# Moving the store and the wrap of the third tile's rows from SyncE's queue to ScalarE's in a recommender tower

## Chip, cores and metric

The kernel runs as one program on the 8 cores of one Trainium2 chip. Every core takes 256 of the 2048 samples and shares nothing with the others. The metric is device time in microseconds of the slowest core.

## What is computed

The reference, cut to what matters:

```python
e = stack([tbl_f[ids[:, f]] for f in range(39)], axis=1)      # (2048, 39, 16)
h = e
for i in range(3):                                            # 128 outputs each
    Wr = W[i].reshape(39, h.shape[1], 128)
    out = relu(einsum('bfd,bgd,fgs->bsd', e, h, Wr) + b[i][None, :, None])
    h, direct = (out[:, :64], out[:, 64:]) if i < 2 else (None, out)
    outs.append(direct)
z = concatenate(outs, axis=1).sum(-1)                         # (2048, 256)
t = relu(concatenate([z, dense_ctx], 1) @ W_top1 + b_top1)
y = relu(t @ W_top2 + b_top2) @ W_top3
```

Every layer multiplies each of the 39 embedding rows with each channel of the layer before, and contracts all these products with a weight matrix.

## The kernel before

**Tiles.** A core's 256 samples are cut into nine tiles (numbers 0 to 8): tile 0 and tile 8 hold 16 samples, the others 32. A sample has 16 columns, so a full tile is 512 columns wide and tile 0 is 256.

**How a tile's rows get to the engines.** GpSimd (POOL) fetches the embedding rows with indirect DMAs, 80 in all (L407): five for tile 0, ten each for tiles 1 and 2 at the start, and the others between its own arithmetic, three tiles ahead. The gathered rows lie in SBUF with a sample on a partition. To bring the fields onto the partitions they are stored to a scratch tensor in DRAM, `x_rows` (`store_part`, L391 to L394, two DMAs for each tile, the first of 9 x 128 pieces of 64 bytes, the second of 96), and then the first rows of that scratch are copied behind its last one (`wrap_rows`, L398), so that shifted windows can be read. The wrap waits until both stores have landed. Then SyncE (SP) loads the tile from the scratch: `load_base` (3 DMAs, L449), `load_pairs` (6 DMAs, L455, after the wrap) and `load_wide` (4 DMAs, L461, each a broadcast to 32 partitions of 20 KB). All these loads go through SP's one queue (q1 in the profile). ScalarE (ACT) has a queue of its own (q10), and the indirect DMAs another (q0).

**What the engines do with them.** VectorE (DVE) multiplies the loaded rows with the former layer's output (`products`, L568). ACT rounds most products to a high part (`round_z`, L758), POOL or DVE makes the low part (`make_lo`, L370), and TensorE (PE) contracts high part, low part or whole products with the weights (L648, L636, L659). ACT then applies bias and ReLU (`finish`, L779, L769; `finish2`, L786). The order for tile j is layer 1 of tile j, layer 0 of tile j+1, layer 2 of tile j, so that layer 0 of the next tile lies in the middle of this one. Each engine follows its own list in program order, and waits on semaphores.

**Order around the change.** SP's list for step j (L486 to L502) is: wait for the products of layer 0 of tile j, base and pairs of tile j+1, wide of tile j+1 (in the place of tile j-1), and then the store and the wrap of tile j+2 (L496 to L499), with a wait in between (`wait_stored`, L464). In step 0 the loads of the top layers' weights follow (`load_top`, L467 to L476, seven DMAs, about 1.1 MB, into the buffer in which the raw weights of layers 1 and 2 were). Two tiles are out of this pattern: tile 0 is stored by SP ahead of all, and tile 1 is stored and wrapped by ACT while it waits for layer 0 of tile 0 (L836 to L840). ACT's list for tile 0 then holds the seven roundings of layer 1, with the rest of the third layer's weight roundings between them (L845 to L856), the two roundings of layer 0 of tile 1 (L858, L859), four `finish` steps of layer 1 (L860, L861), and layer 2.

The semaphores that count here: `gathered[j % 3]`, `x_stored[j % 3]` (both stores of a tile) and `x_wrapped` (one count of 16 for each wrap, in the order of the tiles).

Of the kernel before, what the change touches and what calls it, by code (L numbers as in the profile page):

```python
# [43 lines left out]
TILES = len(TILE_ROWS)  # L44
# [4 lines left out]
GATHERS = [-(-FIELDS // n) for n in GATHER_FIELDS]  # L49
# [42 lines left out]


COPY_X_AT, FINISH2_AT = 6, 4

H1_A, H1_B, X_AGAIN, H2_A, H2_B = range(5)
LATE_FINISH = ((("h2", 4),), (("h2", 5),), (("h2", 6), ("h2", 7)), (("h2", 8), ("h1", 0)),
# [109 lines left out]
def store_parts(j):  # L207

    n = GATHER_FIELDS[j]
    parts = [(0, 0, FIELDS // n, n), (FIELDS // n * n, FIELDS // n, 1, FIELDS % n)]  # L210
    return [part for part in parts if part[3]]
# [15 lines left out]
STORES = [len(store_parts(j)) + (0 if j else len(wrap_parts(j))) for j in range(TILES)]  # L227


def build(nc, t):  # L230
    with ExitStack() as ctx:
# [65 lines left out]
        gathered = [sem(f"rows_gathered{i}") for i in range(AHEAD)]  # L297
# [91 lines left out]
        def store_part(eng, j, part):  # L389

            row, g, gathers, fields = part  # L391
            n = fields * TILE_ROWS[j]
            src = rows[0:n, j % AHEAD, g * DIM:(g + gathers) * DIM].rearrange("p (f d) -> p f d", d=DIM)
            return eng.dma_start(dram(j, row, [[DIM, n], [GATHER_FIELDS[j] * COLS[j], gathers], [1, DIM]]), src)  # L394

        def wrap_rows(eng, j):

            eng.dma_start(dram(j, FIELDS, [[1, WRAP * COLS[j]]]),  # L398
                          dram(j, 0, [[1, WRAP * COLS[j]]])).then_inc(x_wrapped, 16)
# [32 lines left out]
        @block.sync  # L432
        def _(sp):
            def store_fields(j):

                if j:
                    sp.wait_ge(gathered[j % AHEAD], 16 * in_slot(j, LATER_GATHERS))
                for part in store_parts(j):
                    if j == 0:
                        wait_first_gathers(sp, part)  # L440
                    store_part(sp, j, part).then_inc(x_stored[j % AHEAD], 16)

            def window(j, row, lead, c0, c1):

                return dram(j, row + c0, [*lead, [1, (c1 - c0) * COLS[j]]])

            def load_base(j):
                for g in range(PAIR_GROUPS):
                    sp.dma_start(x_base[g * FIELDS:(g + 1) * FIELDS, 0:COLS[j]],  # L449
                                 dram(j, 0, [[COLS[j], FIELDS], [1, COLS[j]]])).then_inc(base_loaded, 16)  # L450

            def load_pairs(j):
                for c0, c1, done in ((0, first_pairs(j), first_pairs_loaded), (first_pairs(j), PAIR_CHUNKS, pairs_loaded)):
                    for g in range(PAIR_GROUPS):
                        sp.dma_start(chunks_of(x_pairs, j, c0, c1)[g * FIELDS:(g + 1) * FIELDS],  # L455
                                     window(j, shift(0, g), [[COLS[j], FIELDS]], c0, c1)).then_inc(done, 16)

            def load_wide(j, t0, t1, done):

                for q in range(QUARTERS):  # L460
                    sp.dma_start(wide_of(j, t0, t1)[q * QUARTER:(q + 1) * QUARTER],  # L461
                                 window(j, q * X_SLOTS, [[0, QUARTER]], t0, t1)).then_inc(done, 16)

            def wait_stored(j):  # L464
                sp.wait_ge(x_stored[j % AHEAD], 16 * in_slot(j, STORES))

            def load_top():  # L467
                with nc.allow_non_contiguous_dma(reason="a few hundred words, once"):
                    for dst, src in ((wt3, t["Wt3"].rearrange("(k r) o -> r (k o)", r=P)),
                                     (bt1, t["bt1"].rearrange("(k r) -> r k", r=P)),  # L470
                                     (bt2, t["bt2"].rearrange("(k r) -> r k", r=P))):
                        sp.dma_start(dst[:, :], src).then_inc(top_weights, 16)
                sp.dma_start(wt1, t["Wt1"][0:2 * P, :].rearrange("(k r) s -> r k s", r=P)).then_inc(top_weights, 16)
                sp.dma_start(wt2, t["Wt2"].rearrange("(k r) s -> r k s", r=P)).then_inc(top_weights, 16)
                sp.dma_start(wt1_dense, t["Wt1"][2 * P:2 * P + DENSE, :]).then_inc(top_weights, 16)
                sp.dma_start(dense, t["dense"]).then_inc(top_weights, 16)  # L476

            sp.dma_start(ids_and_starts[:, :, :], t["ids_and_starts"]).then_inc(ids_loaded, 16)

            store_fields(0)  # L480
            wait_stored(0)
            load_base(0)
            load_pairs(0)
            for part, (t0, t1) in enumerate(FIRST_WIDE):
                load_wide(0, t0, t1, first_wide_loaded[part])
            for j in range(LAST):  # L486
                wait_z_made(sp, j, 0)
                if j == 0:
                    wait_stored(1)
                load_base(j + 1)  # L490
                sp.wait_ge(x_wrapped, 16 * (j + 1))
                load_pairs(j + 1)
                if j:
                    wait_z_made(sp, j - 1, 2)
                load_wide(j + 1, 0, X_SLOTS, wide_loaded[(j + 1) % WIDE_RING])
                if j + 2 < TILES:  # L496
                    store_fields(j + 2)
                    wait_stored(j + 2)
                    wrap_rows(sp, j + 2)  # L499
                if j == 0:  # L500
                    wait_weights(sp, (1, 2))
                    load_top()  # L502
            sp.wait_ge(y_copied, 1)
            sp.dma_start(t["out"], y_row[:, :]).then_inc(y_stored, 16)
            sp.wait_ge(y_stored, 16)
# [237 lines left out]
        def _(act):  # L743
# [7 lines left out]
            def round_z(j, layer, u):  # L751

                kind, (_, c0, c1), r = kind_of(layer, u), units(layer)[u], slice(0, P if layer else PAIR_ROWS)
                n, m = unit_no(j, layer, u), slice(0, c1 - c0)
                act.wait_ge(made[kind], n + 1)
                if n >= HI_RING[kind]:
                    act.wait_ge(used[kind], n + 1 - HI_RING[kind])
                nc.scalar.activation(z_hi[kind][r, n % HI_RING[kind], m, 0:COLS[j]],  # L758
                                     z_of(kind, n)[r, m, 0:COLS[j]], ACT.Copy).then_inc(hi_made[kind], 1)
# [22 lines left out]
            def finish2(j):  # L782
                wait_accumulated(act, j, 2)
                if j:
                    act.wait_ge(sums[1], j)
                nc.scalar.activation(direct2[:, 0:COLS[j]], acc2[:, 0:COLS[j]], ACT.Relu, bias=b2[:, :]).then_inc(out2, 1)  # L786

            def weight_hi(layer, u):

                _, c0, c1 = units(layer)[u]  # L790
                r = slice(0, P if layer else PAIR_ROWS)
                full = kind_of(layer, u) == "full"
                nc.scalar.activation((w_full if full else w_hi)[layer][r, weight_slots(layer, c0, c1), :],
                                     w_raw[layer][r, c0:c1, :], ACT.Copy
                                     ).then_inc((w_full_made if full else w_hi_made)[layer], 1)
# [48 lines left out]
            for j in range(TILES):  # L844
                for i, u in enumerate(split_units(1)):  # L845
                    if i == COPY_X_AT and j < LAST:
                        copy_x(j + 1)
                    if i == DIRECT0_AT and j:
                        finish(j, 0, 2 * QUARTERS)
                    if i == FINISH2_AT and j:  # L850
                        finish2(j - 1)
                    round_z(j, 1, u)
                    if w2_owed:
                        weight_hi(2, w2_owed.pop(0))
                while w2_owed:
                    weight_hi(2, w2_owed.pop(0))  # L856
                if j < LAST:
                    for u in split_units(0):  # L858
                        round_z(j + 1, 0, u)  # L859
                for step in range(QUARTERS):  # L860
                    finish(j, 1, step)  # L861
                for i, u in enumerate(split_units(2)):
                    round_z(j, 2, u)
                    for what, step in LATE_FINISH[i]:
                        if what == "h2":
                            finish(j, 1, step)
                        elif j < LAST:
                            finish(j + 1, 0, step)
                        elif step == 0:
                            top1_relu(0)  # L870
# [61 lines left out]
```

## Time and profile before

| | us |
|---|---|
| three runs | 381.25, 383.38, 385.16 |
| median of them | 383.38 |
| the profiled execution | 384.99 |
| its span (core 1, the slowest) | 383.4 |
| next slowest core in it (core 3) | 380.3 |
| fastest core in it (core 6) | 370.2 |
| PE busy on core 1 | 325.6 (85%) |

The profile is of one execution, on its slowest core unless another is named. Times in it run from the span's start. PE, DVE, ACT, POOL and SP are the engines; "SPq" and "ACTq" are the issuing of DMAs by SP and ACT. A line number belongs to the kernel before.

### The profile page before, as it was taken

What the parts mean: (1) busy time and instruction counts of PE and PEld (TensorE: products, weight loads), DVE (VectorE), ACT (ScalarE), POOL (GpSimd) and SP (SyncE); (2) the same over time, 40 slices, a digit from 0 to 9 for tenths busy, and PEclk for the clock granted to TensorE, in tenths of its full rate; (3) what the DMA queues carried; (4) which work ended last, traced back from release to release, by engine and by line L of the source; (5) the groups of instructions that cost most, each with busy time, mean ns of one, the idle gap of its engine ahead of it and who ended that gap; (6) DMA issues with size and microseconds to landing.
All of it is one profiled execution on the core that took longest, in us unless ns stands there. A gap on an engine that the chain in (4) does not pass through costs nothing.

```text
span 383.4 us, 4946 instructions; the slowest of 8 cores (370.2 to 383.4 us)
## 1 busy us (share of the span) xinstructions
PE 325.6 (85%) x1201; PEld 217.9 (57%) x1201; DVE 284.3 (74%) x299; ACT 243.7 (64%) x368; POOL 259.3 (68%) x181
## 2 busy tenths in 40 slices
PE   0065297987499998999999999999998999699997
PEld 0043284854266665666665656665665567468686
DVE  1411386893699979998999898989997997886610
ACT  0610746961499469947985797689758973874821
POOL 4875076889098979897989798766865475655410
PEclk9999998999599999999999999999999999999996
DMA  6765699299838957865495639472923140000000
GB/s 185 199 123 91 134 194 197 20 239 165 182 52 168 206 95 193 182 117 118 91 198 90 138 71 206 82 175 64 207 48 99 46 93 2 0 1 3 0 0 2
DMA packets 22945, 42.89 MB, mean 112 GB/s; under 512 B 15445, under 2 KB 17710, under 8 KB 20818
## 3 DMA queue, kind: packets, MB, share of 16 engines
q1 hardware_dynamic: 17622, 38.33, 47.5%
q10 hardware_dynamic: 2735, 3.58, 3.4%
q0 software_dynamic: 2560, 0.66, 2.8%
q8 instruction: 11, 0.18, 0.2%
q14 instruction: 17, 0.14, 0.1%
HBM read 41.89 MB, written 0.97 MB: 112 GB/s over the span
## 4 chain that ended last, share of the span: by engine, by line
PE 48%; ACT 15%; DMA 13%; issue 11%; SPq 7%; DVE 4%; POOL 1%; ACTq 0%; DVEq 0%; POOLq 0%
PE bank L659 20%; PE bank L648 16%; PE bank L636 9%; ACT bank L779 9%; DMA x_rows<-embedding_rows 5%; DMA x_pairs<-x_rows 5%; ACT z_hi_pool L758 4%; SPq L455 3%; SPq L461 2%; DMA embedding_rows<-in_tables,table_row 2%; ACT z_hi_own L758 2%; DVE z_pool L568 2%; PE bank L695 2%; SPq L449 1%; PE bank L682 1%
## 5 line engine op out<-in xcount | busy, mean ns | idle before, releaser
L370 POOL TENSOR_TENSOR z_lo_pool<-z_pool,z_hi_pool 128x1024 fp32r<-128x1024 f32 (+4 forms) x96 | 182.1, 1904 | 75.3 <-ACT z_hi_pool L758 66.3
L659 PE MATMUL bank<-z_full,w_full 128*128 128x512 f32 (+6 forms) x318 | 135.3, 563 | 0.0
L758 ACT ACTIVATE z_hi_pool<-z_pool 128x1024 fp32r<-128x1024 f32 (+4 forms) x98 | 82.6, 859 | 60.1 <-DVE z_pool L568 55.9
L779 ACT ACTIVATE bank<-bank,b 32x512 f32<-32x512 f32 (+1 forms) x144 | 85.9, 597 | 34.2 <-remote 17.0
L568 DVE TENSOR_TENSOR z_pool<-x_wide,bank 128x1024 f32<-128x1024 f32 (+2 forms) x90 | 83.6, 953 | 22.5 <-ACT bank L779 19.9
L407 POOL DMA_INDIRECT embedding_rows<-in_tables,table_row x80 | 76.7, 958 | 29.6 <-DVE z_lo_pool L370 13.9
L659 PEld LDWEIGHTS bank<-z_full,w_full 128*128 128x128 f32 (+3 forms) x318 | 61.8, 197 | 47.4 <-issue 42.3
L648 PE MATMUL bank<-z_hi_pool,w_hi 128*128 128x512 f32 (+5 forms) x169 | 71.1, 425 | 8.2 <-ACT z_hi_pool L758 7.3
L568 DVE TENSOR_TENSOR z_full<-x_wide,bank 128x1536 f32<-128x1536 f32 (+5 forms) x45 | 70.6, 1569 | 2.2 <-PE bank L659 2.2
L648 PE MATMUL bank<-z_hi_pool,w_lo 128*128 128x512 f32 (+5 forms) x169 | 62.2, 372 | 0.0
L636 PE MATMUL bank<-z_lo_pool,w_hi 128*128 128x512 f32 (+5 forms) x169 | 60.4, 426 | 0.3 <-POOL z_lo_pool L370 0.3
L370 DVE TENSOR_TENSOR z_lo_own<-z_own,z_hi_own 128x1024 fp32r<-128x1024 f32 (+4 forms) x53 | 50.3, 949 | 9.2 <-ACT z_hi_own L758 7.5
L648 PE MATMUL bank<-z_hi_own,w_hi 128*128 128x512 f32 (+3 forms) x88 | 34.7, 397 | 21.7 <-ACT z_hi_own L758 21.7
L758 ACT ACTIVATE z_hi_own<-z_own 128x1024 fp32r<-128x1024 f32 (+4 forms) x53 | 42.6, 803 | 13.0 <-DVE z_own L568 11.8
L568 DVE TENSOR_TENSOR z_own<-x_wide,bank 128x1024 f32<-128x1024 f32 (+2 forms) x45 | 41.3, 917 | 9.6 <-ACT bank L779 7.9
L648 PEld LDWEIGHTS bank<-z_hi_pool,w_hi 128*128 128x128 f32 (+2 forms) x169 | 32.3, 191 | 25.1 <-issue 20.9
L636 PEld LDWEIGHTS bank<-z_lo_pool,w_hi 128*128 128x128 f32 (+2 forms) x169 | 31.2, 189 | 14.8 <-issue 10.6
L648 PEld LDWEIGHTS bank<-z_hi_pool,w_lo 128*128 128x128 f32 (+2 forms) x169 | 32.5, 193 | 7.7 <-issue 3.6
L648 PEld LDWEIGHTS bank<-z_hi_own,w_hi 128*128 128x128 f32 (+1 forms) x88 | 17.1, 195 | 30.3 <-issue 28.1
L648 PE MATMUL bank<-z_hi_own,w_lo 128*128 128x512 f32 (+3 forms) x88 | 33.3, 381 | 0.0
L636 PE MATMUL bank<-z_lo_own,w_hi 128*128 128x512 f32 (+3 forms) x88 | 26.9, 370 | 0.0
L568 DVE TENSOR_TENSOR z_full<-x_pairs,bank 117x1536 f32<-117x1536 f32 (+2 forms) x11 | 15.5, 1408 | 12.1 <-issue 12.1
(38 smaller groups left out, 161.5 us busy)
## 6 DMA issues: line engine op xcount, KB each, us to landing
x_wide<-x_rows SPq DMA_DIRECT2D x28, 640.0 KB
x_pairs<-x_rows SPq DMA_DIRECT2D x21, 390.0 KB
x_pairs<-x_rows SPq DMA_DIRECT2D x21, 156.0 KB
top<-in_W ACTq DMA_DIRECT2D x2, 1280.0 KB
x_base<-x_rows SPq DMA_DIRECT2D x21, 78.0 KB
embedding_rows<-in_tables,table_row POOLq DMA_INDIRECT x80
x_wide<-x_rows SPq DMA_DIRECT2D x4, 320.0 KB
x_pairs<-x_rows SPq DMA_DIRECT2D x6, 195.0 KB
```

Source lines behind the costliest of these rows:

```text
L370: eng.tensor_tensor(lo[r], z_of(kind, n)[r, m, cols], hi[r].bitcast(F32), ALU.subtract).then_inc(lo_made[kind], 1)
L407: pool.indirect_dma_start(out=rows[:, j % AHEAD, g * DIM:(g + 1) * DIM], out_offset=None, in_=t["tables"], in_offset=bass.IndirectOffsetOn ...
L449: sp.dma_start(x_base[g * FIELDS:(g + 1) * FIELDS, 0:COLS[j]], dram(j, 0, [[COLS[j], FIELDS], [1, COLS[j]]])).then_inc(base_loaded, 16)
L455: sp.dma_start(chunks_of(x_pairs, j, c0, c1)[g * FIELDS:(g + 1) * FIELDS], window(j, shift(0, g), [[COLS[j], FIELDS]], c0, c1)).then_inc(d ...
L461: sp.dma_start(wide_of(j, t0, t1)[q * QUARTER:(q + 1) * QUARTER], window(j, q * X_SLOTS, [[0, QUARTER]], t0, t1)).then_inc(done, 16)
L568: nc.vector.tensor_tensor(out, fields, by, ALU.mult).then_inc(made[kind], 1)
L636: ins = nc.tensor.matmul(acc[:, cols], w_of[r, w, :], z[r, c - c0, :], start=False, stop=(final and c == c1 - 1))
L648: nc.tensor.matmul(acc[:, cols], part[layer][r, w, :], z_hi[kind][r, n % HI_RING[kind], c - c0, cols], start=(c == 0 and part is w_hi), st ...
L659: ins = nc.tensor.matmul(acc[:, cols], w_of, z_full[r, n % FULL_RING, c - c0, cols], start=(c == 0), stop=(final and c == c1 - 1))
L695: ins = nc.tensor.matmul(top2_bank[m][:, cols], wt2[:, k, m * P:(m + 1) * P], act1[:, k, cols], start=(k == 0), stop=(k == steps - 1))
L758: nc.scalar.activation(z_hi[kind][r, n % HI_RING[kind], m, 0:COLS[j]], z_of(kind, n)[r, m, 0:COLS[j]], ACT.Copy).then_inc(hi_made[kind], 1)
L779: nc.scalar.activation(h[q * QUARTER:(q + 1) * QUARTER, cols], acc[src, cols], ACT.Relu, bias=bias[src, :]).then_inc(done, 1)
```

## The change

ACT stores tile 2's rows ahead of the fifth rounding of layer 1 of tile 0, and wraps them behind the last rounding of that layer, after a wait for both stores and for the wrap of tile 1. SP leaves store, wait and wrap of tile 2 out of its step 0, and in step 1 waits for the stores of tile 2 before it loads the base of tile 2. Tiles 3 to 8 stay as they were.

```diff
+STORE_TILE2_AT = 4
...
             for j in range(LAST):
                 wait_z_made(sp, j, 0)
-                if j == 0:
-                    wait_stored(1)
+                if j < 2:
+                    wait_stored(j + 1)
                 load_base(j + 1)
                 sp.wait_ge(x_wrapped, 16 * (j + 1))
                 load_pairs(j + 1)
...
-                if j + 2 < TILES:
+                if 0 < j < TILES - 2:
                     store_fields(j + 2)
                     wait_stored(j + 2)
                     wrap_rows(sp, j + 2)
...
                     if i == FINISH2_AT and j:
                         finish2(j - 1)
+                    if i == STORE_TILE2_AT and j == 0:
+                        act.wait_ge(gathered[2], 16 * GATHERS[2])
+                        for part in store_parts(2):
+                            store_part(act, 2, part).then_inc(x_stored[2], 16)
                     round_z(j, 1, u)
...
+                if j == 0:
+                    act.wait_ge(x_stored[2], 16 * STORES[2])
+                    act.wait_ge(x_wrapped, 16)
+                    wrap_rows(act, 2)
                 if j < LAST:
                     for u in split_units(0):
                         round_z(j + 1, 0, u)
```

ACT's list before, in layer 1 of tile 0 (`z_hi_...` are the roundings; those of 117 partitions are layer 0 of tile 1, the `bank` rows are `finish`):

```order
L793 ACTIVATE w_hi<-top 128x256
L758 ACTIVATE z_hi_pool<-z_pool 128x2x256 [waits pool_products_made]
L758 ACTIVATE z_hi_pool<-z_pool 128x256 [waits pool_products_made]
L749 ACTIVATE bank<-x_base 117x512 [waits x_base_loaded]
L758 ACTIVATE z_hi_own<-z_own 128x2x256 [waits own_products_made]
L758 ACTIVATE z_hi_pool<-z_pool 128x256 [waits pool_products_made,pool_products_used]
L758 ACTIVATE z_hi_pool<-z_pool 117x1024 [waits pool_products_made,pool_products_used]
L758 ACTIVATE z_hi_own<-z_own 117x1024 [waits own_products_made]
L779 ACTIVATE bank<-bank,b 32x256 [waits pool_products_used]
```

The same place in the changed kernel, whose lines are one higher (L395 is the store, L399 the wrap):

```order
L794 ACTIVATE w_hi<-top 128x256
L395 DMA x_rows<-embedding_rows 128x9x16 [waits rows_gathered2]
L395 DMA x_rows<-embedding_rows 96x16
L759 ACTIVATE z_hi_pool<-z_pool 128x2x256 [waits pool_products_made]
L759 ACTIVATE z_hi_pool<-z_pool 128x256 [waits pool_products_made]
L750 ACTIVATE bank<-x_base 117x512 [waits x_base_loaded]
L759 ACTIVATE z_hi_own<-z_own 128x2x256 [waits own_products_made]
L759 ACTIVATE z_hi_pool<-z_pool 128x256 [waits pool_products_made,pool_products_used]
L399 DMA x_rows<-x_rows 16x640 [waits x_stored2,x_wrapped]
L759 ACTIVATE z_hi_pool<-z_pool 117x1024 [waits pool_products_made,pool_products_used]
L759 ACTIVATE z_hi_own<-z_own 117x1024 [waits own_products_made]
L780 ACTIVATE bank<-bank,b 32x256 [waits pool_products_used]
```

Two stores came in ahead of a rounding, and the wrap stands ahead of the roundings of layer 0 of tile 1, with its wait for the stores.

SP's list before, from the wide loads of tile 1 to the pairs of tile 2 (`wt`, `bt` and `top` are `load_top`):

```order
L461 DMA x_wide<-x_rows 32x5120 x4
L394 DMA x_rows<-embedding_rows 128x9x16 [waits rows_gathered2]
L394 DMA x_rows<-embedding_rows 96x16
L398 DMA x_rows<-x_rows 16x640 [waits x_stored2]
L472 DMA wt<-in_Wt 128x2x1 [waits w1_full_made,w1_lo_made,w2_full_made,w2_lo_made]
L472 DMA bt<-in_bt 128x4x1
L473 DMA top<-in_Wt 128x2x512
L474 DMA top<-in_Wt 128x4x256
L449 DMA x_base<-x_rows 39x512 [waits full_products_made]
L455 DMA x_pairs<-x_rows 39x1024 [waits x_wrapped]
```

The same stretch of SP's list in the changed kernel:

```order
L462 DMA x_wide<-x_rows 32x5120 x4
L473 DMA wt<-in_Wt 128x2x1 [waits w1_full_made,w1_lo_made,w2_full_made,w2_lo_made]
L473 DMA bt<-in_bt 128x4x1
L474 DMA top<-in_Wt 128x2x512
L475 DMA top<-in_Wt 128x4x256
L450 DMA x_base<-x_rows 39x512 [waits full_products_made,x_stored2]
L456 DMA x_pairs<-x_rows 39x1024 [waits x_wrapped]
```

Store, wait and wrap are gone from between the wide loads of tile 1 and the top weights, and the base of tile 2 has one more wait.

## Rows read from the trace of the kernel before

**Rows 1.** The page, part 4: shares of the span in the chain that ended last

```profile
PE 48%; ACT 15%; DMA 13%; issue 11%; SPq 7%; DVE 4%; POOL 1%; ACTq 0%; DVEq 0%; POOLq 0%
```

**Rows 2.** Stretches: length; PE, PEld, DVE, ACT, POOL busy; PE clock, DMA share, GB/s

```profile
101.00:108.20 7.20, 7.10 (x15) 4.04 (x16) 6.73 (x10) 6.02 (x9) 2.70 (x3) 0.63 0.64 122
...
187.20:224.30 37.10, 36.07 (x124) 22.74 (x123) 34.03 (x32) 28.10 (x38) 32.85 (x22) 1.00 0.62 129
```

**Rows 3.** VectorE's timeline: start, length, instruction; in brackets idle time before it, and releaser

```profile
98.55 1.23 DVE L568 TENSOR_TENSOR z_own<-x_pairs,bank 117x1024 f32<-117x1024 f32 x1 [8.96 <-DMA x_pairs<-x_rows]
```

**Rows 4.** TensorE's timeline around layer 0 of tiles 1, 2 and 4

```profile
57.48 0.47 PE L648 MATMUL bank<-z_hi_pool,w_hi 117*128 117x512 f32 x1 [0.72 <-ACT z_hi_pool L758]
...
67.40 0.28 PE L648 MATMUL bank<-z_hi_pool,w_hi 128*128 128x256 f32 x1
...
101.10 0.77 PE L648 MATMUL bank<-z_hi_own,w_hi 117*128 117x512 f32 x1 [7.38 <-ACT z_hi_own L758]
...
102.94 4.45 PE L659 MATMUL bank<-z_full,w_full 117*128 117x512 f32 x6
...
108.15 0.40 PE L648 MATMUL bank<-z_hi_pool,w_hi 128*128 128x512 f32 x1
...
176.30 0.39 PE L648 MATMUL bank<-z_hi_own,w_hi 117*128 117x512 f32 x1
...
180.71 0.40 PE L648 MATMUL bank<-z_hi_pool,w_hi 128*128 128x512 f32 x1
```

**Rows 5.** SyncE's timeline of DMA issues, 41 to 84 us

```profile
45.60 3.67 SPq L461 DMA_DIRECT2D x_wide<-x_rows  x4
49.36 15.30 SPq L394 DMA_DIRECT2D x_rows<-embedding_rows  x2
70.83 0.57 SPq L398 DMA_DIRECT2D x_rows<-x_rows  x1
71.66 0.40 SPq L472 DMA_DIRECT2D wt<-in_Wt  x1
...
77.72 3.25 SPq L455 DMA_DIRECT2D x_pairs<-x_rows  x6
```

**Rows 6.** ScalarE's timeline, 48 to 64 us

```profile
50.19 0.94 ACT L758 ACTIVATE z_hi_pool<-z_pool 128x512 fp32r<-128x512 f32 x2 [1.75 <-DVE z_pool L568]
...
56.28 1.06 ACT L758 ACTIVATE z_hi_pool<-z_pool 117x1024 fp32r<-117x1024 f32 x1 [2.25 <-DVE z_pool L568]
```

**Rows 7.** ScalarE's own DMA issues for tile 1, on core 1

```profile
26.33 1.04 ACTq L394 DMA_DIRECT2D x_rows<-embedding_rows  x2
31.02 0.54 ACTq L398 DMA_DIRECT2D x_rows<-x_rows  x1
```

**Rows 8.** ScalarE's timeline for the same issues, on core 7

```profile
28.50 1.02 ACTq L394 DMA_DIRECT2D x_rows<-embedding_rows  x2
35.88 0.54 ACTq L398 DMA_DIRECT2D x_rows<-x_rows  x1
```

**Rows 9.** Core 7's queues, packets, MB, share of 16 engines: 32.2 to 33.2 us

```profile
q1 hardware_dynamic: 98, 0.20, 83.5%
q10 hardware_dynamic: 240, 0.01, 17.9%
```

**Rows 10.** Core 7's queues in the same columns: 33.2 to 34.6 us

```profile
q10 hardware_dynamic: 1028, 0.06, 56.2%
q1 hardware_dynamic: 30, 0.05, 14.6%
```

**Rows 11.** Core 1's queues: 49.4 to 57 us, then 57 to 62 us

```profile
q1 hardware_dynamic: 141, 1.36, 97.5%
...
q1 hardware_dynamic: 78, 1.02, 96.3%
q0 software_dynamic: 63, 0.02, 2.6%
```

**Rows 12.** GpSimd's timeline: the first gather of tile 3

```profile
48.87 0.94 POOL L407 DMA_INDIRECT embedding_rows<-in_tables,table_row  x1 [13.87 <-DVE z_lo_pool L370]
```

## The prediction

> **What bounds the kernel now.** I read the page's chain first, then the stretches of the slowest core, then the timelines of DVE, PE, SP and ACT in the first 110 us. The reader is to see three things.
>
> First, PE sets the pace once the pipeline runs: it holds 48% of the chain [rows 1], and in a steady tile it is busy 36.07 of 37.10 us at full clock [rows 2]. So what counts is how long PE stands still before that, and what it then runs at half clock.
>
> Second, one large hole is left. DVE waits 8.96 us, from 89.59 to 98.55, for the second part of tile 2's pairs [rows 3]; through DVE and ACT that becomes 7.38 us of an idle PE up to 101.10 [rows 4]. Behind it the granted clock is 0.63 [rows 2], a mixture of the two levels 1.2 and 2.4 GHz. The block from the own pair of layer 0 to the first matmul of layer 2 takes 108.15 - 101.10 = 7.05 us there, against 180.71 - 176.30 = 4.41 at full clock [rows 4]: 2.64 us more. The hole costs 7.38 + 2.64 = 10.0 us.
>
> Third, why the pairs are late. SP issues the wide loads of tile 1 from 45.60, then the stores of tile 2 at 49.36. The second store is stuck in the issue until 64.7, and the wrap comes at 70.83, when both stores have landed. Only then does SP issue the top weights (71.66) and, 6.1 us of issuing later, the pairs (77.72) [rows 5]. The stores landed late because they stood in q1 behind the wide loads.
>
> **The change, part by part.**
>
> *What SP loses.* 15.3 us of blocked issue, the wait to 70.8 and the wrap. All of that is waiting in front of the pairs of tile 2. The top weights, which wait only for the weight roundings, go into q1 right behind the wide loads, and their 6.1 us of issuing is off the path of the pairs. With a wrap at any time up to 72, its landing by 75.7 (under 3.7 us, the 31.02 - 27.37 = 3.65 that a store took on core 1 [rows 7]), and the 98.55 - 77.72 = 20.8 us that the pairs took with the top weights ahead of them [rows 3, 5], the pairs are there by 96.5.
>
> *What ACT gains.* Two store issues and a wrap issue: 1.04 and 0.54 us [rows 7]. The stores fall into a 1.75 us wait ahead of the fifth rounding [rows 6], so the issues alone cost nothing; the wrap's 0.6 us would fit into the 2.25 us ahead of 56.28 [rows 6]. The new wait is another matter. ACT is free at 56.28 - 2.25 = 54.03, and behind the waiting wrap stand both roundings of layer 0 of tile 1, the four `finish` steps of layer 1, and all of layer 2 of tile 0. PE waits for the roundings, and DVE for the `finish` steps before its first product of layer 2. So the term that decides is when the two stores land; call the time of the wrap T.
>
> *How late T is.* The trace of before has no store on q10 beside a q1 that is full of 20 KB pieces, so I bound it. From below: 49.5 + 3.65 = 53.2, as on core 1 with a half-empty q1 [rows 7]; then T is 54.0 and costs nothing. From above: the 70.83 at which the stores landed in q1 itself, and as much again as the time of the top weights' 6.1 us if these mix with the last pieces: 76.9. The nearest rows are core 7's. There SP had issued all of tile 0's wide loads when ACT stored tile 1 at 28.50, and ACT's wrap came at 35.88, 6.4 us after the issue of the stores ended and not 3.65 [rows 8]. Between 32.2 and 33.2 q1 still kept the engines 83.5% busy and q10 got through 240 pieces, then, in the 1.4 us in which q1 ran out (30 pieces), 1028 [rows 9, 10]. The store has 9 x 128 + 96 = 1248 pieces, 78 for each of 16 DMA engines, so 240 is what three engines hold, and they can be those that q1 had left. The store waited for q1 to run dry. On core 1 the same shows in a smaller transfer: the first gather of tile 3 is issued at 48.87 [rows 12], and from 49.4 to 57 q0 moves nothing while q1 is 97.5% busy; from 57 to 62 q0 moves 63 pieces and q1 78 [rows 11], that is, about one against one. With one against one the 78 pieces of the store per engine would meet q1's 78/16/5 = 1.0 per engine and us, and few would be through before the wide loads end. So T is where q1 has emptied the wide loads: 70.8, and 1 us more, as the small pieces of the top weights now come right behind them. I take T = 71.8.
>
> *What that costs.* The first rounding of layer 0 starts at T + 0.6, PE 1.2 us later (57.48 - 56.28) [rows 4, 6], after standing still since 56.8, so at half clock: four matmuls in 102.94 - 101.10 = 1.84 us [rows 4], and then the block of 7.05 us, of which the clock, back earlier in it, may take off 0.4. Layer 2 starts on PE at T + 0.6 + 1.2 + 1.8 + 6.6 = T + 10.2, where it started at 67.40 [rows 4]: T - 57.2 = 14.6 us later. DVE, which ran up to the hole with little idle time, comes to the second part of the pairs some 14 us later too, near 103; the pairs are there by 96.5, so the hole and its slow clock go: -10.0. The sum is T - 67.2 = +4.6 us. In a steady tile PE waits 1.0 us [rows 2], which the slow stretch had hidden, and a wait of the same size in layer 1 of tile 1 goes as PE falls further behind ACT; I set these against each other. On the profiled execution that is 384.99 + 4.6 = 389.6, on the median of the runs, 1.6 below it, 388.0. Each microsecond of T is one of the total.
>
> The wide loads of tile 2 wait for tile 0's layer 2 and move by the same 14 us; then q1 is empty of pairs, and their first reader is a whole layer after that of the pairs. Tile 3's store goes behind them as before. I cost both at nothing.
>
> A rule speaks for another sharing of the DMA engines. The Trainium skill, "DMA: Bandwidth & Descriptors", section "Queues, rings and completion order", says that each engine goes round the queues that have work and drains a whole packet, typically 9 to 17 descriptors, before it goes on. By that rule the store would need some six turns of 13 pieces and not 78, which at the gathers' pace is an estimate of T = 63 and 379.2 us; the gathers [rows 11] agree with the turns, core 7 [rows 9] speaks against the bundles. As a mechanism of this kernel it is rival B.
>
> **The rivals.**
>
> *A. The stores land at once (faster).* ACT's place is the wait of 2.25 us before 56.28; the price is nothing as long as T is below 55.6. For it: core 1's own 3.65 us for tile 1 [rows 7]. Against it: q1 was not full then, and core 7. Then the hole's 10.0 us go, less 1.0 us of steady waiting, and less what is left of the wait: the pairs could start when the wide loads end, at 70.8, and with 20.8 us be there at 91.6, 2.0 after DVE wants them at 89.59. So -10.0 + 1.0 + 2.0 = -7.0: 376.4.
>
> *B. The store takes turns, many pieces in each (faster, a little).* Nothing moves before 57, when q0's first piece did [rows 11], and all is over when q1 has run dry, at 70.8; I take the middle, T = 63.9, and T - 67.2 = -3.3: 380.1. For it: the gathers do get turns. Against it: in 32.2 to 33.2 on core 7 thirteen engines' worth of pieces did not move.
>
> *C. ACT's queue jams (slower still).* The second store could block in the issue as SP's did for 14.7 us. Against it: on core 7 both went out in 1.02 us into a queue that did not move for 3 us [rows 8]. Or T goes to its upper end, 76.9: 393.1.
>
> Of these A ends on the other side. The point between gain and loss is T = 67.2.
>
> **How the numbers follow.** Forecast, T between 69.5 and 75 (385.7 to 391.2): 0.69. A: 0.12. B: 0.14. C: 0.05. A measurement of this kernel tells about 1%, 3.8 us, from no change; in the forecast that is T above 71.0, to which I give seven tenths of it. Slower by over 1%: 0.69 x 0.7 + 0.05 = 0.53. Within 1%: 0.69 x 0.3 = 0.21, and most of B, 0.09: 0.30. Faster: A and the rest of B, 0.05: 0.17. The range, 378 to 392, holds the forecast and most of B, and leaves out A and most of C.
>
> **What would show it.** Right: after the change ACT stands still from 54 to near 71.8 ahead of the wrap, released by the store; layer 2 of tile 0 starts on PE near 82; DVE waits no more for pairs of tile 2; q10's pieces move where q1 runs out. Wrong: an ACT wait that ends before 67, or a wrap below 56; a wait of DVE on the pairs of tile 2 that is still there, which would add to the loss; or a PE that makes up the 14 us by other ways than the hole.

## The result, and the profile after

The changed kernel takes 391.46 us (median of 10 runs, 389.35 to 395.35), the kernel before 383.4 (10 runs, 381.25 to 386.5): 1.0198 times as long, with a 95% interval of 1.016 to 1.0236. The profiled execution of the changed kernel took 390.4 us, its span is 388.8, again on core 1. The forecast was 388.0: the median lies inside the forecast range of 378 to 392, 0.5 below its upper end. In some executions the cores of one die show a lower granted clock and the time is longer (405.73 and 401.92 us among those of the kernel before beside e1 to e4); medians of the kernel before and ratios with an interval leave these out.

ACT's timeline on core 1 from the stores to the `finish` steps of layer 1, beside [rows 6]:

```profile
48.45 0.38 ACTq L395 DMA_DIRECT2D x_rows<-embedding_rows  x1
...
48.87 11.89 ACTq L395 DMA_DIRECT2D x_rows<-embedding_rows  x1
60.86 0.94 ACT L759 ACTIVATE z_hi_pool<-z_pool 128x512 fp32r<-128x512 f32 x2 [11.61 <-issue]
...
64.28 0.42 ACT L759 ACTIVATE z_hi_pool<-z_pool 128x256 fp32r<-128x256 f32 x1 [1.34 <-issue]
70.98 0.50 ACTq L399 DMA_DIRECT2D x_rows<-x_rows  x1
71.63 1.06 ACT L759 ACTIVATE z_hi_pool<-z_pool 117x1024 fp32r<-117x1024 f32 x1 [6.94 <-DMA x_rows<-embedding_rows]
```

ACT stops twice. The second store (96 pieces) is stuck in its issue for 11.89 us, which holds up the fifth rounding of layer 1; the experiments call this the jam. Then the wrap waits for both stores, up to 70.98. That is T, the time of the wrap; the forecast took 71.8.

TensorE on the same core, beside [rows 4]: the two stops, the start of layer 2 of tile 0 (79.86), a short stop in layer 1 of tile 1, then layer 0 of tile 2 (106.39) and layer 2 of tile 1 (111.73):

```profile
61.63 0.55 PE L649 MATMUL bank<-z_hi_pool,w_hi 128*128 128x256 f32 x1 [8.43 <-ACT z_hi_pool L759]
...
72.83 0.47 PE L649 MATMUL bank<-z_hi_pool,w_hi 117*128 117x512 f32 x1 [4.41 <-ACT z_hi_pool L759]
...
79.86 0.28 PE L649 MATMUL bank<-z_hi_pool,w_hi 128*128 128x256 f32 x1
...
90.23 0.69 PE L649 MATMUL bank<-z_hi_pool,w_hi 128*128 128x512 f32 x1 [1.09 <-ACT z_hi_pool L759]
...
106.39 0.40 PE L649 MATMUL bank<-z_hi_pool,w_hi 117*128 117x512 f32 x1
...
111.73 0.40 PE L649 MATMUL bank<-z_hi_pool,w_hi 128*128 128x512 f32 x1
```

The hole before layer 0 of tile 2 is gone. VectorE reads the second part of tile 2's pairs, for which it waited 8.96 us [rows 3], without any wait:

```profile
101.31 1.22 DVE L569 TENSOR_TENSOR z_own<-x_pairs,bank 117x1024 f32<-117x1024 f32 x1
```

The stretches of core 1, stage by stage (columns as in [rows 2]). First before: layer 1 of tile 0; layer 0 of tile 1; layer 2 of tile 0 with layer 1 of tile 1; layer 0 of tile 2; layer 2 of tile 1 with layer 1 of tile 2.

```profile
45.20:57.50 12.30, 11.35 (x54) 9.94 (x54) 10.64 (x17) 6.68 (x13) 6.83 (x7) 1.00 0.94 181
57.50:67.40 9.90, 7.34 (x19) 4.07 (x19) 6.96 (x9) 6.37 (x13) 6.30 (x5) 0.83 0.93 191
67.40:92.60 25.20, 23.80 (x106) 17.05 (x105) 20.09 (x21) 16.95 (x25) 21.89 (x17) 1.00 0.72 140
92.60:108.20 15.60, 8.22 (x20) 4.61 (x19) 9.18 (x11) 7.09 (x10) 5.47 (x5) 0.67 0.82 154
108.20:138.20 30.00, 30.00 (x106) 19.74 (x105) 28.62 (x25) 21.96 (x29) 27.43 (x18) 1.00 0.80 155
```

The same five after the change, and, as a sixth row, the stretch behind the short stop of 1.09 us:

```profile
46.00:72.80 26.80, 13.74 (x53) 11.93 (x53) 13.45 (x19) 6.80 (x14) 6.83 (x7) 0.81 0.92 190
72.80:79.90 7.10, 7.07 (x19) 4.58 (x20) 4.22 (x7) 6.11 (x13) 6.33 (x5) 0.76 0.69 193
79.90:106.40 26.50, 25.10 (x107) 18.38 (x106) 24.43 (x26) 18.01 (x26) 22.40 (x17) 0.94 0.75 150
106.40:111.70 5.30, 5.30 (x19) 3.39 (x18) 2.22 (x3) 3.91 (x7) 2.80 (x3) 1.00 0.71 182
111.70:143.60 31.90, 30.85 (x106) 19.33 (x105) 30.31 (x27) 24.25 (x31) 29.10 (x20) 1.00 0.59 114
90.20:93.80 3.60, 3.57 (x9) 2.83 (x10) 3.50 (x4) 2.22 (x3) 3.51 (x2) 0.53 0.97 211
```

The differences, from stretch to stretch, are the whole account of core 1 in these two executions: +0.8 (layer 1 of tile 0 starts at 46.0, not 45.2), +14.5, -2.8, +1.3, -10.3, +1.9, together +5.4. The spans differ by the same 388.8 - 383.4 = 5.4.

The queues of core 1 show what T waits for (packets, MB, share of 16 DMA engines; q1 is SP's queue with the loads, q10 ACT's with the stores): 49 to 56 us; then 56 to 61; then 68 to 70.

```profile
q1 hardware_dynamic: 142, 1.27, 106.8%
...
q1 hardware_dynamic: 80, 1.07, 100.0%
q10 hardware_dynamic: 73, 0.00, 1.5%
...
q10 hardware_dynamic: 897, 0.06, 33.8%
q1 hardware_dynamic: 827, 0.02, 27.0%
```

From 49 to 56 no piece of the store moves. From 56 to 61 it gets 73 pieces beside 80 of q1, about one for one. From 61.00 to 61.95 the packet records alternate: seven pieces of the store, seven of 20 KB. In the last 2 us, as the 20 KB pieces run out, some 870 of the store's 1248 pieces move (the rest of the 897 packets are of 4 bytes). The bundles of 9 to 17 descriptors that the Trainium skill gives as typical ("DMA: Bandwidth & Descriptors", section "Queues, rings and completion order"), which by the prediction's estimate would have brought T to 63, are not in these records.

### The profile page after: what moved, and what is told of

Same layout as the page of the kernel before. It is cut to its first block, busy times and chain, and to the rows that moved or that the text cites. A ratio compares the mean times of both kernels' runs of the same rounds, so it can differ in the third digit from the quotient of the medians.

```text
span 388.8 us, 4948 instructions; the slowest of 8 cores (381.4 to 388.8 us)
## 1 busy us (share of the span) xinstructions
PE 327.1 (84%) x1201; PEld 220.2 (57%) x1201; DVE 284.0 (73%) x299; ACT 243.8 (63%) x368; POOL 259.5 (67%) x181
## 4 chain that ended last, share of the span: by engine, by line
PE 57%; ACT 19%; issue 9%; DMA 8%; another core or an unknown queue 2%; DVE 2%; ACTq 1%; POOL 1%; DVEq 0%; POOLq 0%
PE bank L660 24%; PE bank L649 20%; ACT bank L780 11%; PE bank L637 11%; DMA x_rows<-embedding_rows 6%; ACT z_hi_pool L759 5%; DMA embedding_rows<-in_tables,table_row 2%; ACT z_hi_own L759 2%; PE bank L696 2%; DVE z_pool L569 1%; PE bank L683 1%; ACT w_hi L794 1%; DMA ids_and_starts<-in_ids_and_starts 1%; POOL embedding_rows L408 1%
## 5 line engine op out<-in xcount | busy, mean ns | idle before, releaser
L649 PE MATMUL bank<-z_hi_pool,w_hi 128*128 128x512 f32 (+5 forms) x169 | 73.7, 440 | 20.8 <-ACT z_hi_pool L759 19.9
L649 PE MATMUL bank<-z_hi_pool,w_lo 128*128 128x512 f32 (+5 forms) x169 | 64.4, 385 | 0.0
L649 PEld LDWEIGHTS bank<-z_hi_pool,w_hi 128*128 128x128 f32 (+2 forms) x169 | 33.4, 198 | 39.1 <-issue 34.8
L649 PE MATMUL bank<-z_hi_own,w_hi 128*128 128x512 f32 (+3 forms) x88 | 34.6, 396 | 12.0 <-ACT z_hi_own L759 12.0
L637 PEld LDWEIGHTS bank<-z_lo_pool,w_hi 128*128 128x128 f32 (+2 forms) x169 | 31.5, 191 | 14.7 <-issue 10.6
L649 PEld LDWEIGHTS bank<-z_hi_pool,w_lo 128*128 128x128 f32 (+2 forms) x169 | 34.0, 201 | 8.2 <-issue 3.9
```

Source lines behind the costliest of these rows:

```text
L637: ins = nc.tensor.matmul(acc[:, cols], w_of[r, w, :], z[r, c - c0, :], start=False, stop=(final and c == c1 - 1))
L649: nc.tensor.matmul(acc[:, cols], part[layer][r, w, :], z_hi[kind][r, n % HI_RING[kind], c - c0, cols], start=(c == 0 and part is w_hi), st ...
```

## The experiments

Theory W is the prediction's: the wait for the landed stores, T, carries the loss. Theory J: the blocked issue (the jam) that stops layer 1 carries it. The experiments ran on three chips. The kernel before, run beside them, had a median of 382.7 us beside e1 to e4, 383.1 beside e5, e6 and the repeats, and 382.9 beside e7 and e8. On the chips of e1 to e4, e7 and e8 the slowest cores are among 4 to 7.

**e1, the wrap by SP.** ACT's wait goes, its stores stay.

```diff
                 if j == 0:
                     wait_weights(sp, (1, 2))
                     load_top()
+                    wait_stored(2)
+                    wrap_rows(sp, 2)
...
-                if j == 0:
-                    act.wait_ge(x_stored[2], 16 * STORES[2])
-                    act.wait_ge(x_wrapped, 16)
-                    wrap_rows(act, 2)
```

> The changed kernel, but SP issues the wrap of tile 2, behind its top weights; ACT keeps the two stores. Only ACT's wait for the landed stores is gone. If that wait alone carries the loss (theory W, the prediction's: the issues cost nothing), layer 0 of tile 1 starts on PE near 57.5 us on core 1 as before the change, the hole before layer 0 of tile 2 stays gone, and the time falls by 15.3 us from the changed kernel's 391.5 to about 376. If the blocked issue of the second store carries most of it (theory J), ACT still stands 10 to 12 us in the issue, layer 0 of tile 1 starts on PE near 68.4, where layer 1 ends in the changed kernel, and the time falls by 4.4 to about 387.

Measured: 384.89 us, 1.0076 times the kernel before (1.0033 to 1.0118). ACT on core 5, the slowest:

```profile
48.81 11.42 ACTq L395 DMA_DIRECT2D x_rows<-embedding_rows  x1
...
66.42 1.06 ACT L761 ACTIVATE z_hi_pool<-z_pool 117x1024 fp32r<-117x1024 f32 x1 [2.26 <-DVE z_pool L571]
```

The jam is still there and now shows: layer 0 of tile 1 starts on PE at 67.6, where J expected 68.4. Of the loss of 1.98% some 0.76% is left: about 4.7 of 7.6 us are gone with the wait. Theory W as written (376) falls, since the issues do cost something once nothing hides them. J's 387 is 1.009 times the kernel before and lies inside the interval, so this run alone would speak for J. But it takes away one of two delays that run side by side; what the other one is worth in the changed kernel, e2 and e7 ask.

**e2, the stores behind layer 1.**

```diff
-                    if i == STORE_TILE2_AT and j == 0:
-                        act.wait_ge(gathered[2], 16 * GATHERS[2])
-                        for part in store_parts(2):
-                            store_part(act, 2, part).then_inc(x_stored[2], 16)
                     round_z(j, 1, u)
...
                 if j == 0:
+                    act.wait_ge(gathered[2], 16 * GATHERS[2])
+                    for part in store_parts(2):
+                        store_part(act, 2, part).then_inc(x_stored[2], 16)
                     act.wait_ge(x_stored[2], 16 * STORES[2])
```

> The changed kernel with ACT's two stores moved from the fifth rounding of layer 1 to behind the last one, right ahead of the wrap's wait. The jam, if any, then falls into a stretch in which ACT waits anyway. Theory W: the stores land when the wide loads of tile 1 have left q1, wherever ACT issues them; the wrap comes at 71 to 77 us (the later end as the top weights, no longer held up, now mix in), and the time is 391 to 397. Theory J: what costs is that layer 1 is stopped for 8.4 us; layer 1 now ends near 56.8, the stores move as soon as they are issued, and the time falls by some 4 us or more, to 387 or less.

Measured: 391.81 (the profiled execution) and 391.92 us, and 395.87 and 403.95 in two others; the median is 393.89. ACT on core 5:

```profile
54.40 9.88 ACTq L395 DMA_DIRECT2D x_rows<-embedding_rows  x2
73.01 0.50 ACTq L399 DMA_DIRECT2D x_rows<-x_rows  x1
73.66 1.06 ACT L759 ACTIVATE z_hi_pool<-z_pool 117x1024 fp32r<-117x1024 f32 x1 [18.92 <-DMA x_rows<-embedding_rows]
```

Layer 1 runs through (its last rounding starts at 54.33), and nothing is gained: T is 73.0. J, which expected 387 or less, falls for the changed kernel.

**e7, the small store first.** The changed kernel with the order of the two stores turned round.

```diff
-                        for part in store_parts(2):
+                        for part in reversed(store_parts(2)):
                             store_part(act, 2, part).then_inc(x_stored[2], 16)
```

> The changed kernel with the two parts of the store of tile 2 in the other order: first the 96 pieces, then the 1152. In the changed kernel q10's first piece moved at 56.2 us and the second issue came free at 60.8, when some 80 of 1248 pieces had gone. If the second issue waits until the pieces of the DMA ahead of it in its queue have largely moved (theory K), it now has 6 pieces per DMA engine ahead of it and comes free by 58, though q10 moves no earlier. If it waits for room that the big store's own pieces need, or for the wide loads in q1 (theory L), it stays near 60 or later. The wrap comes at 70 to 72 on core 1 and the time is 389 to 393 by both.

Measured: 392.73 us (2 runs). ACT on core 5:

```profile
48.33 0.83 ACTq L395 DMA_DIRECT2D x_rows<-embedding_rows  x2
...
71.00 0.50 ACTq L399 DMA_DIRECT2D x_rows<-x_rows  x1
71.66 1.06 ACT L759 ACTIVATE z_hi_pool<-z_pool 117x1024 fp32r<-117x1024 f32 x1 [16.93 <-DMA x_rows<-embedding_rows]
```

Both issues take 0.83 us: no jam at all. Theory L falls by that. K had the way right but not its reason: no piece of the store moved on this core before 55.9 us, so the second issue did not wait for the pieces ahead of it. The wrap still comes at 71.00 and the time does not fall. This is the cleanest proof: the same T with and without the jam, and the same time.

**e4, the wide loads behind the stores.** What makes T late? The changed kernel with one wait more on SP:

```diff
+                if j == 0:
+                    wait_stored(2)
                 load_wide(j + 1, 0, X_SLOTS, wide_loaded[(j + 1) % WIDE_RING])
```

> The changed kernel with one more wait: SP issues the wide loads of tile 1 only when ACT's stores of tile 2 have landed. Only what stands in q1 beside the stores is changed (the pairs of tile 1 still do). If the full q1 starves q10 (both theories), the stores land by 57 us, the wrap needs no wait, ACT's blocked issue shrinks from 11.9 us to 7 or less, and layer 0 of tile 1 starts on PE near 62. The wide loads are issued at 57 to 60 and are in near 78, up to 4 us late. Time 378 to 385. If the pieces are slow for another reason, the wrap stays at 68 or later and the wide loads come after 88: 400 or more.

Measured: a median of 379.43 us, with four of six executions between 376.8 and 379.8. ACT on core 5, then the queues of that core from 49.2 to 51.5 and from 53.5 to 56 us:

```profile
49.21 1.16 ACTq L395 DMA_DIRECT2D x_rows<-embedding_rows  x1
...
56.75 0.50 ACTq L399 DMA_DIRECT2D x_rows<-x_rows  x1
```

```profile
q1 hardware_dynamic: 45, 0.33, 69.1%
q10 hardware_dynamic: 240, 0.01, 7.1%
...
q10 hardware_dynamic: 1035, 0.06, 29.5%
q1 hardware_dynamic: 21, 0.09, 16.9%
```

T falls to 56.75 and the wrap waits for nothing; layer 0 of tile 1 starts on PE at 58.6. The wide loads beside the store are what made it late. Even here the pairs of tile 1 in q1 hold it: 240 pieces move at once, what three engines hold, and the rest when the pairs run out. The price: VectorE waits 2.09 us on core 5 at the first product of layer 1 of tile 1 that reads the new wide loads (73.15). The profile names ACT, but VectorE's wait for the wide loads (L549) passes only at 72.9 and the one for ACT right behind it, and on core 3 the profile itself names `x_wide` (2.52 us). So the late wide loads are the price. VectorE also still waits 2.09 us on core 5 for the pairs of tile 2 (90.83), which in this kernel have the top weights ahead of them.

**e3, SP stores ahead of the wide loads.** ACT's part of the change is taken out; SP does this:

```diff
+                if j == 0:
+                    store_fields(2)
                 load_wide(j + 1, 0, X_SLOTS, wide_loaded[(j + 1) % WIDE_RING])
...
                 if j == 0:
+                    wait_stored(2)
+                    wrap_rows(sp, 2)
                     wait_weights(sp, (1, 2))
                     load_top()
```

> No store and no wrap on ACT: SP issues the stores of tile 2 between the pairs and the wide loads of tile 1, and the wrap behind the wide loads, ahead of the top weights. If a store is late only because the wide loads stand ahead of it or beside it, both stores land by 60 us on core 1, the pairs of tile 2 are issued near 68 and are in by 89.6; the hole before layer 0 of tile 2 (10.0 us with its slow clock) goes, and nothing waits on ACT. Against it: the wide loads of tile 1 start later by the time that the second store blocks SP, some 6 to 9 us, and DVE, which wants them at 72.5, may wait 2 to 4 us. Time 376 to 380, against 383.4 before. If 64-byte pieces are slow in themselves, SP is blocked for 12 us or more again, the wide loads come after 80, and the time is 388 or more.

Measured: a median of 376.84 us, with three of four executions between 375.8 and 377.7 and one at 398.88. SP on core 5:

```profile
47.06 5.14 SPq L395 DMA_DIRECT2D x_rows<-embedding_rows  x2
52.24 1.88 SPq L462 DMA_DIRECT2D x_wide<-x_rows  x4
59.26 0.57 SPq L399 DMA_DIRECT2D x_rows<-x_rows  x1
```

SP is blocked for 5.1 us, the wrap comes at 59.3, the pairs of tile 2 are issued at 72.8, and VectorE waits 0.60 us for them (1.74 on core 4, nothing on the other six). This kernel beats both: the hole is all but gone, and VectorE waits nowhere for the wide loads that start later.

**e5 and e8, only the top weights moved.** The kernel before, with `load_top` (and its wait) behind `load_wide` of tile 2 instead of ahead of tile 2's base; the stores and the wrap stay on SP, behind the wide loads.

```diff
                 load_wide(j + 1, 0, X_SLOTS, wide_loaded[(j + 1) % WIDE_RING])
+                if j == 1:
+                    wait_weights(sp, (1, 2))
+                    load_top()
...
-                if j == 0:
-                    wait_weights(sp, (1, 2))
-                    load_top()
```

> The kernel before, with SP's load of the top weights moved from ahead of the base and pairs of tile 2 to behind tile 2's wide loads; SP keeps the stores and the wrap of tile 2 where they were. It asks what makes the hole before layer 0 of tile 2. If it is SP's blocked store and late wrap alone (the prediction's reading: all of that is waiting in front of the pairs), the pairs are issued 6 us earlier, near 72, and the hole of 9 us shrinks by no more than that 6: 377 to 380 us, with DVE still 3 us or more late on the slowest core. If the top weights' own bytes ahead of the pairs in q1 are a part of it too, the hole goes almost wholly and the time is 374 to 377.

> e5 once more, the kernel before with the top weights behind tile 2's wide loads, for an interval: 375 to 377, 2% below the kernel before.

Measured: e5 375.6 us; e8, on another chip, 378.65, 0.9878 times the kernel before (0.9806 to 0.9949) and so above the 375 to 377 that were expected. SP and VectorE of e5 on core 3, the slowest:

```profile
69.11 0.57 SPq L398 DMA_DIRECT2D x_rows<-x_rows  x1
69.79 1.45 SPq L449 DMA_DIRECT2D x_base<-x_rows  x3
71.80 2.66 SPq L455 DMA_DIRECT2D x_pairs<-x_rows  x6
```

```profile
87.08 1.23 DVE L568 TENSOR_TENSOR z_own<-x_pairs,bank 117x1024 f32<-117x1024 f32 x1 [0.48 <-DMA x_pairs<-x_rows]
```

With the wrap as late as before (69.1, against 70.83 in [rows 5]) the pairs are issued at 71.8 and used 15.3 us later. Before, it was 77.72, and 20.8 us later [rows 3, 5]. So the issuing of the top weights cost 6 us, and the 5.5 us that the pairs now take less are put down to the weights' bytes ahead of them in q1; together that is the hole. e8 gains 1.2%, not the 2% expected; its core 5 still waits 1.56 us.

**e6, both.** e3, and the diff of e5 on top of it.

> e3 (SP stores tile 2 ahead of the wide loads of tile 1) with the top weights moved behind tile 2's wide loads as well. In e3 SP was held 8.2 us in the top weights and DVE still waited 0.6 us for the pairs of tile 2 on core 5. If those waits are all that was left, the gain over e3 is within 1 us: 375.5 to 377. If the top weights also slowed the wide loads of tile 1, up to 2 us more: 373.5.

Measured: 376.72 us, 0.9802 times the kernel before (0.9695 to 0.991): the same as e3 on its chip. No core waits for the pairs of tile 2 any more, and nothing is gained by it: there was only one hole to remove.

**The repeats.** b1 is the kernel before once more, a1 the changed kernel.

> The kernel before once more, for a second trace on the chip of the other runs: the hole before layer 0 of tile 2 on each core. If the hole is 7 us or more on the slowest core here too, the loss of the change is that of the sum (+4 to +6 on this core); if it is 5 us or less, the change gives back less and loses 8 us or more.

> The changed kernel once more, for a second trace on the same chip. The wrap of tile 2 comes at 65 to 72 us on all cores, the second store is blocked 9 to 12 us in ACT's issue, layer 2 of tile 0 starts on PE 12 us later than before on the slowest core, and no core waits for the pairs of tile 2.

Measured: 382.7 and 390.54 us; on core 1, the slowest of both or level with it, spans of 380.7 and 388.9, +8.2. The wait for the pairs of tile 2 in b1 is 7.76 us on core 1, 4.87 to 8.12 on all. In a1 the wraps come at 64.1 to 72.5, the second stores are blocked 10.6 to 11.9 us, and no core waits for tile 2's pairs. Layer 2 of tile 0 starts 16.9 us later than in b1 on core 1 (64.4 and 81.3), where 12 was expected. The expectation of b1 missed as well: the wait is above 7 us on the slowest core, and the loss is 8.2 all the same, not 4 to 6. By the five stretches the repeats give +16.9 up to layer 2 of tile 0, then -2.9, -7.6 and +1.8.

## Why the prediction was right, and where its size was off

*T.* Right in cause and size: 70.98 against 71.8, the pieces moved where q1 ran out, and e4 shows that the wide loads decide it. From the wrap to layer 2 of tile 0 it took 79.86 - 70.98 = 8.9 us, not 10.2. So layer 2 started 12.5 us late where 14.6 was forecast.

*The issues cost nothing.* Wrong as a statement, nothing lost by it: the second store was blocked for 11.9 us, as rival C had it in its first half. e2 and e7 show that the wait behind it hides the jam whole; e1 shows what it costs uncovered, 0.8% of the time. The evidence, 1.04 us on core 1 and core 7's 1.02 us [rows 7, 8], came from tile 1's stores, with smaller pieces in q1 beside them: on core 7 374 packets with 0.79 MB from 28.4 to 32.2 us, against the 142 with 1.27 MB above. q1 was full in both (96.1% and 106.8%).

*What SP loses.* Half right. Taking SP's stall away removed the hole, but "all of that is waiting in front of the pairs" left out the top weights: they, too, stood in front of the pairs, and e5 removes the hole with SP's stall in place.

*The hole.* Right for this execution: -10.3 against -10.0. Between the repeats it is -7.6, as that hole was smaller.

*The steady waits.* "I set these against each other" was mis-sized here: they cost +3.2 us. 1.9 of it (1.8 in the repeats) is layer 2 of tile 1 with layer 1 of tile 2, which ran 30.0 us long without a wait behind the hole and takes 31.9 otherwise; that the other engines had run ahead while PE stood is the likely reason, not one that was tried. The other 1.3 is layer 1 of tile 1. Its idle time did not change (1.4 us in both), but behind its short stop PE ran at half clock (0.53 from 90.2 to 93.8). That is not the change's doing: in the repeats it is the kernel before that has the half clock there (0.53 from 76.4 to 80.0, against 1.00 from 91.7 to 95.3 in a1), and the stretch gets 2.9 us shorter. On this execution the terms come to +5.4 against a sum of +4.6.

*The step that failed* is the last: "On the profiled execution that is 384.99 + 4.6 = 389.6, on the median of the runs, 1.6 below it, 388.0". The 389.6 was near (390.4 profiled, 390.54 in the repeat, median 391.46). But the time by which that execution lay above its median was, as far as two traces show it, time that the change replaces: its hole was larger. In b1, 2.7 us shorter on core 1, VectorE gets the second part of the pairs at 95.84, not 98.55, and PE stands 4.75 us, not 7.38:

```profile
95.84 1.23 DVE L568 TENSOR_TENSOR z_own<-x_pairs,bank 117x1024 f32<-117x1024 f32 x1 [7.76 <-DMA x_pairs<-x_rows]
98.39 0.77 PE L648 MATMUL bank<-z_hi_own,w_hi 117*128 117x512 f32 x1 [4.75 <-ACT z_hi_own L758]
```

so layer 2 of tile 1 starts at 105.5 there, not at 108.2. (An earlier difference, 2.59 us of waiting for the pairs of tile 1 at 58.72, is not it: layer 2 of tile 0 starts 3.0 us later by it than in b1, but layer 0 of tile 2 starts on PE at 92.6 in both.) After the change the hole is gone, large or small, and layer 2 of tile 1 starts at 111.7 and 111.8 in both traces. So the loss is 8.2 us between the repeats and 5.4 between the profiled executions, and 1.6 should not have been taken off. Core 3, whose hole was 5.81 us of idle PE, fits: its span grows by 387.7 - 380.3 = 7.4. That the size of the hole is why the execution lay 1.6 above its median is argued from two traces of before, not shown over all runs. With the T that was measured the prediction's sum gives 387.2; that the range holds the median owes something to its width. Of the 3.5 us between forecast and median, 1.6 is this step, 0.8 the terms on that execution, and 1.1 the distance of the changed kernel's profiled execution from its own median.

## What to carry to other kernels

A store moved to another engine's queue did not get past the large loads of the first queue here: look when such loads end, and put the store ahead of them or hold them back, as e3 and e4 do. Before moving the wait that shows, list everything that stands in the queue ahead of the late load; here moving loads that nobody read before 345 us (e5, core 3) took away all but 0.48 us of the hole's wait and left the kernel faster. And when a sum made on one execution is carried to the median, ask first whether its excess lies in a stretch that the change replaces.

## What the runs showed of the hardware that was not expected

Whether a DMA's issue blocked its engine depended on what stood ahead of it in its own queue: 96 pieces behind 1152 that do not move block ACT for 11.89 us (9.9 for both issues in e2), 1152 behind 96 that do not move either do not block (0.83 us for both in e7). That is not all of it, as the first order went through in 1.02 us on core 7 for tile 1 [rows 8] and in 0.38 + 1.16 us in e4, where q10 moved at once; what else it depends on stays open.

Nothing of q10 moved from 48.5 to 56 us in the changed kernel, and then it shared one for one with q1. Why it got no turn at all in the first 7 us is open as well.

The same stop of 1.09 us in layer 1 of tile 1 was followed by half clock in one execution of each kernel and by full clock in the other, on core 1: first matmul 0.69 us at 90.23 in the changed kernel and 0.48 at 91.75 in its repeat, 0.47 us at 77.69 in the kernel before and 0.66 at 76.40 in its repeat. What told them apart was not tried.
